# Weight remainders of the expert layers: computed on VectorE in quarters, with w1 and w2 loaded apart

### What is the reference?

```python
buf = jnp.zeros((E, capacity + 1, D), x.dtype).at[e_idx.ravel(), pos_c.ravel()].add(...)
buf = buf[:, :capacity]                                  # E=8, capacity=640, D=256
h = jax.nn.gelu(jnp.einsum('ecd,edh->ech', buf, w1) + b1[:, None, :], approximate=False)
out = jnp.einsum('ech,ehd->ecd', h, w2) + b2[:, None, :]  # w1: 256x1024, w2: 1024x256
gathered = out[e_idx, pos_g]
weights = (gates * valid).astype(x.dtype)
y = jnp.einsum('ned,ne->nd', gathered, weights)
x = _layernorm(x + y.reshape(B, T, D), axis=-1)
```

### Which lines change?

The remainders of the next expert's weights move from GpSimd to VectorE, in four pieces of 128x1024 elements, one after the input split of each of the output tiles 0 to 3. ScalarE's cast of w1 moves from after Gelu 2 to after Gelu 5, and that of w2 from after Gelu 4 to after Gelu 7. w1 and w2 get semaphores of their own: each raw buffer is loaded again when its own remainders are done, each cast waits for its own load, and TensorE waits for the w2 remainders only before the output tiles.

```diff
             def load_weights(e):
                 if e >= 2:
-                    sp.wait_ge(s_wlo, 2 * (e - 1))
-                sp.dma_start(raw1, w1_d[e]...).then_inc(s_w, 16)
-                sp.dma_start(raw2, w2_d[e]...).then_inc(s_w, 16)
+                    sp.wait_ge(s_w1lo, KC * (e - 1))
+                sp.dma_start(raw1, w1_d[e]...).then_inc(s_w1, 16)
+                if e >= 2:
+                    sp.wait_ge(s_w2lo, KC * (e - 1))
+                sp.dma_start(raw2, w2_d[e]...).then_inc(s_w2, 16)
...
         def _(pool):
-            def weight_remainders(e):
-                for n, (raw_w, parts_w) in enumerate(((raw1, w1s[e % 2]), (raw2, w2s[e % 2]))):
-                    pool.wait_ge(s_whi, 2 * (e - 1) + n + 1)
-                    pool.tensor_tensor(parts_w[:, 1], raw_w, parts_w[:, 0].bitcast(F32),
-                                       ALU.subtract).then_inc(s_wlo, 1)
-
             for e in range(EXPERTS):
-                if e + 1 < EXPERTS:
-                    weight_remainders(e + 1)
...
         def _(pe):
...
                 if e:
-                    pe.wait_ge(s_wlo, 2 * e)
+                    pe.wait_ge(s_w1lo, KC * e)
                 for m in range(HK):
...
+                if e:
+                    pe.wait_ge(s_w2lo, KC * e)
                 for t in range(ST):
...
         def _(act):
-            def weight_half(e, n):
-                raw_w, parts_w = ((raw1, w1s[e % 2]), (raw2, w2s[e % 2]))[n]
-                act.wait_ge(s_w, 32 * e)
+            def first_half(e):
+                act.wait_ge(s_w1, 16 * e)
                 if e >= 2:
+                    act.wait_ge(s_h, HK * (e - 1))
+                act.copy(w1s[e % 2][:, 0], raw1).then_inc(s_w1hi, 1)
+
+            def second_half(e):
+                act.wait_ge(s_w2, 16 * e)
+                if e >= 2:
                     act.wait_ge(s_y, ST * (e - 1))
-                act.copy(parts_w[:, 0], raw_w).then_inc(s_whi, 1)
+                act.copy(w2s[e % 2][:, 0], raw2).then_inc(s_w2hi, 1)
...
-                    if e + 1 < EXPERTS and m in (2, 4):
-                        weight_half(e + 1, m // 2 - 1)
+                    if e + 1 < EXPERTS and m == 5:
+                        first_half(e + 1)
+                if e + 1 < EXPERTS:
+                    second_half(e + 1)
                 for t in range(ST):
...
         def _(dve):
...
+            def remainder(e, t):
+                k = t % KC
+                if t < KC:
+                    dve.wait_ge(s_w1hi, e)
+                    dve.tensor_tensor(w1s[e % 2][:, 1, k], raw1[:, k], w1s[e % 2][:, 0, k].bitcast(F32),
+                                      ALU.subtract).then_inc(s_w1lo, 1)
+                elif t < 2 * KC:
+                    part = slice(HK // KC * k, HK // KC * (k + 1))
+                    dve.wait_ge(s_w2hi, e)
+                    dve.tensor_tensor(w2s[e % 2][:, 1, part], raw2[:, part],
+                                      w2s[e % 2][:, 0, part].bitcast(F32), ALU.subtract
+                                      ).then_inc(s_w2lo, 1)
...
                     if e + 1 < EXPERTS:
                         for tt in TURNS[t]:
                             turned(e + 1, tt)
+                        remainder(e + 1, t)
                     n = ST * e + t
                     dve.wait_ge(s_y, n + 1)
```

More of the change, by code:

```diff
@@ L1045, in experts @@
         tp = [ctx.enter_context(nc.psum_tensor(f"tp{i}", [P, HALF], F32)) for i in range(2)]
-        s_b1, s_bias, s_w = sem("s_b1"), sem("s_bias2"), sem("s_w")
-        s_whi, s_wlo = sem("s_whi2"), sem("s_wlo2")
+        s_b1, s_bias = sem("s_b1"), sem("s_bias2")
+        s_w1, s_w1hi, s_w1lo = sem("s_w1"), sem("s_w1hi"), sem("s_w1lo")
+        s_w2, s_w2hi, s_w2lo = sem("s_w2"), sem("s_w2hi"), sem("s_w2lo")
         s_rows = [sem(f"s_rows{i}") for i in range(2)]
@@ L1074, in load_weights @@
                 if e >= 2:
-                    sp.wait_ge(s_wlo, 2 * (e - 1))
-                sp.dma_start(raw1, w1_d[e].rearrange("(k p) n -> p k n", p=P)).then_inc(s_w, 16)
-                sp.dma_start(raw2, w2_d[e].rearrange("(k p) n -> p k n", p=P)).then_inc(s_w, 16)
+                    sp.wait_ge(s_w1lo, KC * (e - 1))
+                sp.dma_start(raw1, w1_d[e].rearrange("(k p) n -> p k n", p=P)).then_inc(s_w1, 16)
+                if e >= 2:
+                    sp.wait_ge(s_w2lo, KC * (e - 1))
+                sp.dma_start(raw2, w2_d[e].rearrange("(k p) n -> p k n", p=P)).then_inc(s_w2, 16)
             load_rows(0)
```

### Where does the old version spend its time?

The page is one execution under the profiler, slowest core; times in us unless marked ns, Lnnn a source line. Parts: engine busy times, 40 slices in busy tenths (PEclk is TensorE's granted clock), DMA queues, the critical chain, the costliest instruction groups (busy, mean ns, idle before and its releaser), DMA issues. The chain is left out here.

```text
span 1142.4 us, 19340 instructions
## 1 busy us (share of the span) xinstructions
PE 947.5 (83%) x7589; PEld 536.9 (47%) x7589; DVE 690.3 (60%) x1119; ACT 647.8 (57%) x750; POOL 435.1 (38%) x294
## 2 busy tenths in 40 slices
PE   4499999998998999998999899732578898889970
PEld 2233333433433433432434333331578898779860
DVE  5846375477486278586357643473467755775526
ACT  1178977776786776786776789700323332333224
POOL 1454063052078044048234125035144453445221
PEclk8699999999999999999999999955688998889885
DMA  5476343142354332324414315101533434342228
GB/s 199 162 236 227 120 153 125 39 153 79 121 189 148 120 131 102 116 92 176 160 45 152 119 49 182 39 24 37 183 93 109 108 54 98 107 112 24 24 40 278
DMA packets 67094, 134.94 MB, mean 118 GB/s; under 512 B 8467, under 2 KB 40148, under 8 KB 66224
## 3 DMA queue, kind: packets, MB, share of 16 engines
q1 hardware_dynamic: 47520, 84.55, 22.1%
q0 software_dynamic: 19472, 49.04, 14.6%
HBM read 71.95 MB, written 61.95 MB: 117 GB/s over the span
## 5 line engine op out<-in xcount | busy, mean ns | idle before, releaser
L520 ACT ACTIVATE prob<-spsum 128x1024 f32<-128x1024 f32 x512 | 492.9, 1021 | 154.6 <-PE spsum L683 151.8
L707 PE MATMUL opsum<-prob,val 128*17 128x512 f32 x2048 | 270.3, 600 | 9.8 <-DVE oraw L939 9.7
L683 PE MATMUL spsum<-area_q 32*128 32x512 f32 x1536 | 138.4, 431 | 11.7 <-ACT prob L520 9.6
L683 PE MATMUL spsum<-stacks 32*128 32x512 f32 x1536 | 134.5, 428 | 5.5 <-ACT prob L520 4.6
L683 PEld LDWEIGHTS spsum<-area_q 32*128 32x128 f32 x1536 | 72.4, 185 | 129.4 <-ACT prob L520 75.2
L441 POOL TENSOR_TENSOR onorm<-oraw,oden 128x512 f32<-128x512 f32 x32 | 42.2, 1318 | 236.6 <-DVE oden L946 236.5
L683 PEld LDWEIGHTS spsum<-stacks 32*128 32x128 f32 x1536 | 72.7, 184 | 121.0 <-ACT prob L520 67.9
L410 POOL TENSOR_TENSOR square<-raw 128x512 bf16<-128x512 f32 x32 | 60.3, 1884 | 172.4 <-DVE raw L793 172.3
L946 DVE RECIPROCAL oden<-oden 128x256 f32<-128x256 f32 x64 | 112.2, 1753 | 2.2
L1121 POOL DMA_INDIRECT sum_scratch<-eo,add_idx x40 | 62.1, 1553 | 129.3 <-ACT eo L1210 129.3
L1201 ACT ACTIVATE hraw<-hp,b 128x640 f32<-128x640 f32 x64 | 50.9, 796 | 86.4 <-DVE hid L1283 46.2
(11 more groups left out here) (168 smaller groups left out, 1158.4 us busy)
## 6 DMA issues: line engine op xcount, KB each, us to landing
split_scratch<-area_s POOLq DMA_DIRECT2D x56, 512.0 KB, 3.9
stacks<-split_scratch SPq DMA_DIRECT2D x32, 512.0 KB, 5.7
area_k<-in_w SPq DMA_DIRECT2D x16, 1024.0 KB, 7.3
area_q<-split_scratch SPq DMA_DIRECT2D x28, 512.0 KB, 5.1
dispatched<-blank POOLq DMA_DIRECT2D x1, 5300.0 KB, 22.3
rows<-dispatched SPq DMA_DIRECT2D x8, 662.5 KB, 4.2
xT<-in_xT SPq DMA_DIRECT2D x4, 1024.0 KB, 8.4
res<-in_x SPq DMA_DIRECT2D x4, 1024.0 KB, 8.5
```

What stands on the lines that cost most here:

```text
L520: act.activation(prob[u % NPB][:], spsum[u % NSB][:].rearrange("p a n -> p (a n)"), ACT.Exp, scale=HD ** -0.5).then_inc(s_exp, 1)
L683: ins = pe.matmul(spsum[u % NSB][:, j % 2, :], kst[par][rows, a, P * kt:P * (kt + 1)], qst[par][rows, b, cols], start=i == 0, stop=i == 2 ...
L707: ins = pe.matmul(opsum[32 * j:32 * j + HD + 1, :], val[b % 2][:, kt, h0 + j, :], prob[(2 * s + j // 2) % NPB][:, HALF * (j % 2):HALF * (j ...
```

### How long did it take before?

| | |
|---|---|
| Time, median of 3 runs | 1145.06 us (1143.75 to 1150.14) |
| The profiled execution: its own time | 1144.24 us |
| The profiled execution: span of the profile | 1142.4 us |
| Attention and routing | 0 to about 805 us |
| Experts | about 805 to 1107 us |
| Sums read back, layernorm, output | about 1107 to 1142 us |
| TensorE busy, share of the span | 947.5 us, 83% |
| VectorE busy | 690.3 us, 60% |
| ScalarE busy | 647.8 us, 57% |
| GpSimd busy | 435.1 us, 38% |

### What happened to the run time?

Faster: a run takes 5.2% less time than it did.

The changed kernel takes 1087.64 us (median of 8 runs, 1087.2 to 1089.84). The kernel before has a median of 1147.99 us (8 runs, 1143.75 to 1150.14). The ratio is 0.9479, with a 95% interval of 0.9462 to 0.9496: 5.2% faster.

The account below looks back on a forecast made before the run. TensorE was taken to set the pace in the expert stage, held up from outside in seven of eight experts. 8.07 - 0.4 = 7.7 us, times seven, gave 54 us off: 1145.06 - 54 = 1091 us, range 1087 to 1099 us.

Parts of the forecast that it names:

- the right pair of instructions: Expert stage: beside GpSimd's remainders a VectorE cast takes 4.34 us instead of 0.49, a subtraction 5.05 instead of 0.83.
- GpSimd's work taken away: Seven of eight experts: the change removes GpSimd's remainders and adds four VectorE subtractions of 128x1024; 54 us off.
- 3.85 + 4.22 = 8.07 us of hold: Loss in an expert that prepares weights: VectorE's cast and subtraction held, so Gelu and TensorE wait; 8.07 us.
- 0.4 us that the change would cost: Allowance per expert for the cast after the sixth Gelu and for the first tile: 0.4 us.
- 7.7 us net: Gain in each of seven experts: 8.07 - 0.4 = 7.7 us.
- The new work on VectorE: Second matmul's tiles: each added subtraction at most 1.33 us; 2.6 us with other work fit in a 2.9 us tile.
- two output buffers to cover a late bias: Second matmul of an expert: two output buffers cover a late tile; no separate time given.
- The cast after Gelu 5: Hidden stage: the cast after the sixth Gelu delays the seventh by under 1 us; VectorE is then not behind.
- nothing on the loads: Weight loads: they start about an expert ahead of use in both versions; no time given for them.
- The rival: Second matmul's tiles: scatter-add issues block VectorE, subtractions take 5.05 us, tiles 6.4 us; 1187 us; chance of slower 0.02.
- 54 us predicted: Whole kernel: 7.7 us times seven experts, 54 us off; attention, last expert and final normalisation unchanged.
- 1145.06 us: Time of the kernel before, from which the forecast subtracted 54 us to get 1091 us.

### Why was the prediction right?

The prediction was 1091 us with a range of 1087 to 1099 us, and the kernel took 1087.64 us, near the low end of that range.

**The cause.** The main cause of the 5% is that GpSimd's weight remainders no longer run while VectorE splits hidden tiles. There a cast of 0.49 us took 4.34 us and a subtraction of 0.83 us took 5.05 us, because each waited until the GpSimd instruction that was running had ended (with the same GpSimd work cut into pieces of 256 elements, they waited only 0.5 and 0.4 us each). With the remainders moved to VectorE and nothing else changed, the kernel took 1089.97 us against 1147.24 us of the kernel before beside it; with the late casts and separate loads but the remainders still whole on GpSimd, it took 1158.83 us. The prediction read the right pair of instructions and nearly the right cost.

**What it attributed too narrowly.** It told the gain as GpSimd's work taken away. What had to go was the collision, not the engine. With GpSimd still computing both remainders whole, but started once all hidden tiles were split, the kernel took 1088.67 us, as fast as the change. With VectorE computing them in the hidden stage, where the time is short, it took 1119.12 us, about half of the gain. So in the output stage either engine will do. In the hidden stage it mattered which engine did the work, and in what pieces: whole on GpSimd the kernel took 1147.24 us, whole on VectorE 1119.12 us, and on GpSimd in eight pieces each 1119.35 us.

Hidden tiles, weights and input tiles lie in SBUF; TensorE's results, which the bias and the input split read, lie in PSUM. The Trainium skill, "SBUF — State Buffer", section "Who interferes with whom", describes the SBUF port pair that VectorE and GpSimd share as taken for a whole instruction, the other engine then blocking fully. It says that casts which use both of VectorE's ports, and instructions with two SBUF inputs against a GpSimd instruction that reads SBUF, contend for it. This case agrees: the SBUF cast and the subtraction with two SBUF inputs waited to the end of the 4.63 and 4.79 us instructions; with the same work in eight pieces the waits fell to 0.5 and 0.4 us; and instructions that read PSUM stayed at 0.41 to 0.43 us beside a GpSimd remainder. Which ports the cast used no trace shows.

**The size of an expert's loss.** The prediction took 3.85 + 4.22 = 8.07 us of hold as the loss, less 0.4 us that the change would cost, 7.7 us net. The traces have 8.0 us on average (56.1 us in seven experts). The sum was nearly right by two terms that it did not name and that nearly cancel, which is luck. In expert 5 the last hidden tile was split 23.3 us after the expert's start before and 16.7 us after, so only 6.6 us of the 8.07 were left by then: VectorE has idle time in the hidden stage, and with hidden tiles already waiting it skips that. Against this, TensorE ran slower after its wait. From the end of that split to the start of the second output tile it took 1.15 us instead of 0.65, and that tile itself took 4.19 us instead of 3.08. The mean granted clock was 0.80 in the 10.2 us up to that tile's start and 0.68 in the 4.3 us from there on, and 1.00 in the same expert after. That is 6.6 + 0.5 + 1.1 = 8.2 us, against 8.3 us measured for that expert.

**The new work on VectorE.** Estimated at most 1.33 us a quarter, measured 1.215 us. That it fits into a tile (taken as 2.9 us, measured 3.05) beside about 1.3 us of other work, with two output buffers to cover a late bias, was right: TensorE is busy for 29.40 of 29.40 us in an expert.

**The cast after Gelu 5.** It was given up to 0.4 us an expert together with the first tile. It doesn't cost TensorE that: the hidden stage takes 14.24 us, as in the last expert, which has no cast. The first output tile takes 3.15 us instead of 3.07. With the old places of the casts and the joint load kept, the seven experts together took 1.4 us longer, and 1.06 us of it fell in one expert, where a cast waited 0.98 us for its load. The prediction put nothing on the loads, because they start about an expert ahead of use; in that run they start only about 10 us ahead of the cast, which uses them first.

**The rival.** The strongest way to a slower kernel was that the issue of GpSimd's scatter-adds would hold VectorE's new subtractions. It went the other way. The subtractions kept their 1.21 to 1.22 us in every tile, and a scatter-add's issue took 1.94 to 2.04 us in place of 1.55 us where it started during a subtraction. TensorE doesn't wait for it: it is busy throughout.

**The rest.** In the traces the difference is 55.1 us, against 54 us predicted, and in the medians of 8 runs it is 60 us. The prediction subtracted from 1145.06 us, the median of three runs. The kernel before varies between its executions (1143.75 to 1150.14 us), its profiled one (1144.24 us) was among the shortest, and its median in later runs was 1147 to 1150 us. What makes it vary wasn't tested.

### What carries over to other kernels?

When an instruction shows six or nine times its usual duration in a trace, look for an instruction of another engine that runs beside it and ends just before it does. Go by single instructions, not by the other engine's busy share: GpSimd was only 38% busy, and its two instructions an expert cost 8 us of 37. Before moving work to another engine, try moving it in time. Put it beside instructions that don't meet it (here VectorE's work on PSUM), or cut it into pieces, which here gave half of the gain (1119.35 us). And put added work where the engine that sets the pace doesn't soon need what it delays: the 4.6 to 4.9 us of VectorE work an expert made the kernel 29 us longer when done in the hidden stage (1119.12 us) than when done in the output stage (1089.97 us, casts and loads alike), where TensorE shows no wait for it.

### What did the runs show of the hardware?

- A stall can cost more than its length. Where TensorE had waited in the output stage for a late hidden tile, the next output tile of 24 matmuls mostly took 3.5 to 5.3 us instead of 3.0 to 3.1, with the granted clock at 1.2 instead of 2.4 GHz for a part of it (mean 0.68 over 4.3 us in expert 5 of the kernel before). It isn't so each time. With the remainders whole on VectorE in the hidden stage the stalls were much alike from expert to expert, and yet one took 33.8 us at a mean clock of 0.95 and the next 32.1 us at 1.00.
- With GpSimd's work cut into pieces, the two engines take turns instruction by instruction: eight GpSimd pieces of a w1 remainder took 8.4 us in a stretch where VectorE split hidden tiles, while the uncut one took 4.63 us and let VectorE finish nothing.
- VectorE's subtraction of two SBUF tiles lengthens the issue of a GpSimd scatter-add that starts during it (1.94 to 2.04 instead of 1.55 us), while a scatter-add issue that is under way does not lengthen a VectorE cast in SBUF (0.49 us).
